# Pairing the turned tiles of two token blocks in the first layer, and moving their loads along

**Trace summary.** How to read it: one execution, slowest core, us unless ns; L and a number is a source line. 1 busy time by engine, 2 the same in 40 slices (tenths; PEclk the granted TensorE clock), 3 DMA queues, 4 the chain that set the end, 5 groups by cost and what they waited for, 6 DMA issues and landing times.

```text
span 1199.3 us, 18309 instructions
## 1 busy us (share of the span) xinstructions
PE 1166.6 (97%) x5806; PEld 934.7 (78%) x5807; DVE 404.8 (34%) x777; ACT 293.0 (24%) x506; POOL 186.8 (16%) x206
## 2 busy tenths in 40 slices
PE   6999998999999999999999999999999999999998
PEld 4666786787788888888888877888888888888887
DVE  4103543544233333333333334233333314233334
ACT  3212453521222222222222222121211112121211
POOL 2002166643500000000000002202020110202020
PEclk9999999999999999999999998999999999999999
DMA  9652589895432222222222223405031130404031
GB/s 322 238 217 95 203 312 339 297 308 158 141 115 79 87 79 79 87 79 79 87 79 81 85 79 114 175 1 175 0 125 50 49 126 0 175 0 175 0 130 45
DMA packets 69969, 151.84 MB, mean 127 GB/s; under 512 B 9233, under 2 KB 17937, under 8 KB 68146
## 3 DMA queue, kind: packets, MB, share of 16 engines
q1 hardware_dynamic: 57154, 111.57, 26.8%
q0 software_dynamic: 12784, 39.86, 9.5%
HBM read 88.74 MB, written 62.65 MB: 126 GB/s over the span
## 4 chain that ended last, share of the span: by engine, by line
PE 95%; DVE 2%; DMA 2%; ACT 1%; issue 1%; POOL 0%; SPq 0%; DVEq 0%; ACTq 0%; POOLq 0%
PE L L1374 8%; PE L L1375 8%; PE Rb L1376 7%; PE Rb L1374 7%; PE L L1376 7%; PE Rb L1375 7%; PE K L1374 5%; PE K L1376 5%; PE K L1375 5%; PE M L1374 5%; PE M L1375 5%; PE M L1376 5%; PE Rb L1475 3%; PE M L1402 2%; PE K L1721 2%; PE K L1678 2%
## 5 line engine op out<-in xcount | busy, mean ns | idle before, releaser
L752 POOL DMA_INDIRECT yb<-ys_d,pos_fix x64 | 61.2, 956 | 329.1 <-DVE xres L1323 311.1
L1374 PE MATMUL L<-weh,xgh 128*128 x260 | 107.2, 412 | 1.8 <-issue 1.8
L1374 PE MATMUL Rb<-weh,hTh 128*128 x256 | 106.5, 416 | 0.0
L1374 PE MATMUL K<-x1h,w13h 128*128 128x512 f32 x256 | 103.1, 403 | 3.0 <-DVE x1l L1354 3.0
L1275 DVE TENSOR_TENSOR xgl<-K,xgh 128x512 fp32r<-128x512 f32 x66 | 45.7, 693 | 171.6 <-ACT xgh L907 171.6
L1376 PE MATMUL K<-x1h,w13l 128*128 128x512 f32 x256 | 102.2, 399 | 0.0
L1374 PE MATMUL M<-w2h,gTh 128*128 128x512 f32 x256 | 101.6, 397 | 0.5 <-DVE gTl L462 0.5
L1375 PE MATMUL K<-x1l,w13h 128*128 128x512 f32 x256 | 102.1, 399 | 0.0
L1375 PE MATMUL L<-wel,xgh 128*128 x260 | 101.9, 392 | 0.0
L1375 PE MATMUL M<-w2l,gTh 128*128 128x512 f32 x256 | 101.6, 397 | 0.0
L1376 PE MATMUL L<-weh,xgl 128*128 x260 | 101.4, 390 | 0.0
(11 more groups left out here) (241 smaller groups left out, 2143.7 us busy)
## 6 DMA issues: line engine op xcount, KB each, us to landing
xr<-xs_d SPq DMA_DIRECT2D x68, 256.0 KB, 2.6
w2c<-in_L_cond_w_dram SPq DMA_DIRECT2D x8, 2048.0 KB, 8.4
ys_d<-yo SPq DMA_DIRECT2D x64, 256.0 KB, 2.0
xtok<-in_x_dram SPq DMA_DIRECT2D x32, 256.0 KB, 7.3
x_d<-x1tok SPq DMA_DIRECT2D x8, 1024.0 KB, 9.4
xres<-x_d SPq DMA_DIRECT2D x8, 1024.0 KB, 10.1
x1T_d<-xp SPq DMA_DIRECT2D x7, 1024.0 KB, 4.7
out_dram<-xres SPq DMA_DIRECT2D x7, 1024.0 KB, 4.8
```

The lines of the kernel that those rows point to most:

```text
L752: pool.indirect_dma_start(out=yb[:, c, :], out_offset=None, in_=ys_d, in_offset=bass.IndirectOffsetOnAxis(ap=pos_fix[:, c:c + 1].bitcast(U ...
L1374: mm(o, ah, bh_, start=start, stop=False)
```

**Starting point.**

- median of 3 runs: 1199.1 us (1198.54 to 1200.33)
- the profiled execution: its own time, its span: 1200.95 us, 1199.3 us
- TensorE busy: 1166.6 us, 97% of the span
- VectorE busy, ScalarE busy, GpSimd busy: 404.8 us, 293.0 us, 186.8 us
- chain that ended last: share of TensorE, VectorE, DMA, ScalarE: 95%, 2%, 2%, 1%
- granted TensorE clock, mean: 0.993
- the loop over blocks 3 to 7 in the span: about 127 to 231 us

**Computes.**

```python
# first layer, per block b
h     = gelu(layernorm(cond) @ w1 + b1)
x_a, x_b = split(h @ w2 + b2)                  # rank-8 factors of each block
layer = base_layer + einsum('bdr,bkr->bdk', x_a, x_b)
x     = x + (x + x @ layer)                    # x1 in the kernel
# second layer: mixture of experts with a shared branch
shared = silu(x @ w1) * (x @ w3) @ w2
s      = sigmoid(concat(x, t_emb) @ router_W)
combine = top-2 of (s + router_bias), normalised gates
routed  = sum over the 2 chosen of 8 experts of gate * (gelu(x @ W1e) @ W2e)
x      = x + (shared + routed) / 3
```

**Change tried.** In a block, tile 0 of x is turned after half 1 (before: 2), tile 1 after half 3 (before: 4), tiles 2 and 3 after halves 5 and 6 as before. In every block of the loop but block 4, the tiles of x1 are turned after halves 1, 3, 5 and 7 (before: 0, 1, 3 and 7). So three times in a block a tile of x and one of x1 stand directly behind one another, behind the same half. The loads of x in the sync engine's loop take the new halves too. `K_USES` is built from the same tables, so the order in which the two banks are used changes with them; the four loops of the engines change likewise.

```diff
-        X_AFTER = {2: 0, 4: 1, 5: 2, 6: 3}
+        X_AFTER = {1: 0, 3: 1, 5: 2, 6: 3}
 
         def t_after(b):
-            return {0: 0, 1: 1, 2: 2, 3: 3} if b == EARLY + 1 else {0: 0, 1: 1, 3: 2, 7: 3}
+            return {0: 0, 1: 1, 2: 2, 3: 3} if b == EARLY + 1 else {1: 0, 3: 1, 5: 2, 7: 3}
         LATE_AFTER = {4: 0, 5: 1, 6: 2, 7: 3}
...
                 for half in range(2 * KC):
                     if (b, half) in PIECE_AT:
                         load_piece(sp, PIECE_AT[b, half] + 1)
-                    if half in (2, 4, 5, 6) and b + 2 < NB:
-                        load_x(b + 2, (2, 4, 5, 6).index(half))
+                    if half in X_AFTER and b + 2 < NB:
+                        load_x(b + 2, X_AFTER[half])
```

**Outcome.** The kernel needs nearly the same time, 0.34% more.

The changed kernel takes 1204.08 us (median of 21 runs, 1201.56 to 1206.61), the kernel before 1200.56 us in as many (1196.35 to 1202.95). The ratio is 1.0034, with a 95% interval of 1.0024 to 1.0043: slower by about 4.1 us (2.9 to 5.2).

The account below looks back on a forecast made before the run. The prediction took TensorE to bound the loop and summed 2.4 + 0.7 - 0.1 us, with 0.4 absorbed by a later wait of the shared branch, to +2.6 us: 1201.7 us, range 1199.2 to 1203.8.

Parts of the forecast that it names:

- The wait moves to tile 3 of x and leaves 2.4 us more behind it: Block 6: tile 3 of x needs tile 2's bank, so TensorE waits earlier with more work left, 2.4 us later.
- the first wait of block 6, 1.60 us, would vanish and give nothing: Block 6, tile 1 of x: the 1.60 us wait vanishes because tile 0 is freed ahead of the cut.
- Pairing saves no TensorE time: Paired turns on TensorE: a turned tile costs 0.4 us alone or behind another; at most 0.1 us saved in all.
- New waits of 0.8 and 1.3 us in blocks 3 and 4: Blocks 3 and 4: VectorE frees tile 0 behind routing work; TensorE wants the bank about 0.8 and 1.3 us earlier.
- Nothing in front of piece 5 moves with the turns: Block 6: scatter landing at 198.2 us, piece 5's 8.9 us load and ScalarE's cut at 208.55 us stay unmoved.
- 0.7 us because the early waits push the scatter: Blocks 3 and 4: block 6's wait swallows most of the early waits; about 0.7 us pushes the scatter too.
- The sum, +2.6 us: Loop and shared branch: 2.4 + 0.7 - 0.1, and 0.4 absorbed by a later wait of the shared branch.
- The forecast direction, slower by over 0.2%: Whole kernel: slower by over 0.2% was given 0.50, within 0.2% 0.42, faster by over 0.2% 0.08.
- What was argued for the other side: Block 6: scatter and piece 5 land 3 us earlier as x's loads move ahead, 1198.8 us; within 0.2% had 0.42.

**Why the prediction was wrong, and what in it held.**

**The outcome and its cause.** The change makes the kernel slower by 0.34% (0.24 to 0.43%), 1204.08 us against 1200.56. A block's base product is a row of 8 halves of 6 matmuls each; between them TensorE turns tiles of x, the input, and of x1, the first layer's result, through two shared banks. The main cause is where one long wait of TensorE falls in this program. In block 6, ScalarE and VectorE, which work in order, sit before the cut of a weight piece whose load lands near 209 us, and everything they owe TensorE comes after it. Six kernels were traced, and in the five that have the wait it ends 3.04 or 3.05 us after ScalarE starts on that piece, wherever it stands. In the old order it stood at the last turned tile of the block, and 21.60 us of program followed until the shared branch. With x1's tile 2 moved from half 3 to half 5, tile 3 of x takes the bank of tile 2 of x, which is cut only behind the piece. The wait then falls before half 7, and 23.99 us follow. Moving x1's turns alone gave this loss entire (ratio to before 1.0027, 23.99 us behind the wait, no new wait elsewhere), and moving x's turns alone gave none (0.9995, 21.26 us behind it). Putting x1's turns back in block 6 alone gave back only about half (1201.93 us, ratio 1.0016, 22.24 us behind the wait); why not more is open. With the piece cut behind half 7 instead of half 4, the long wait was gone and the paired kernel took 1199.86 us, the time of before.

**The wait moves to tile 3 of x and leaves 2.4 us more behind it: held.** 23.99 less 21.60 is 2.39 us. That the first wait of block 6, 1.60 us, would vanish and give nothing also held: the second grew from 4.54 to 6.93 us.

**Pairing saves no TensorE time: held.** A tile of x1 directly behind one of x starts 0.44 us after it (153.44 and 153.88 us in the changed kernel), and the base product follows as it did before.

**New waits of 0.8 and 1.3 us in blocks 3 and 4: held** (0.84 and 1.25 us). They come from VectorE, which has the routing work ahead of the cut of tile 0. They cost little, since block 6 waits for a load in any case: with x's turns alone moved, 1.5 us of such waits stand in the trace and the time is that of before.

**Nothing in front of piece 5 moves with the turns, but 0.7 us because the early waits push the scatter: the size came out, the mechanism failed.** The long wait ended 0.67 us later in the loop, but not because of the scatter. The changed kernel's VectorE came to the cut of piece 4 at 197.74 us and did not wait for the scatter at all, and piece 5's load even began 0.6 us earlier. The load itself took 10.19 us against 8.86. Over the six traces it took 8.9 to 11.3 us. Two of these kernels, the changed one and the one with the late cut, have the same program up to half 4 of block 6. Their loads began 70.38 and 70.44 us after block 3's first product and took 10.19 and 10.59 us. So much of this term may be chance differences between single traces; why the trace of before has the shortest load is open.

**The sum, +2.6 us: right for the stages it adds up, and the step that failed.** The prediction added up the loop and the shared branch and put everything behind them, and the clock, at nothing, without a reason. For its own stages it is right: +3.06 us in the loop and -0.33 us in the shared branch (a wait of 0.5 us there shrank to 0.2), 2.7 us together. The 21 runs give +4.1 us, with a lower end of 2.9. What the sum lacks goes with TensorE's granted clock. In the traces, the stage from the first expert's GELU to ScalarE's next cut of x1 (at 719.89 us before, 724.27 us after) runs the same instructions in every kernel. It took 415.0 us before and 416.6 us in the changed kernel, whose clock was 0.91 over its first 20 us against 1.00. Of the six traces four had that low stretch and took 416.6 to 417.0 us, two did not and took 414.9 and 415.0 us. The pair of traces hides this, because the trace of before lost 2.7 us in its last stage in the same way. In the runs, the mean granted clock was 0.988 to 0.993 in 23 executions of the changed kernel and 0.988 to 0.996 in 35 of the one before, timed later beside the experiments; it was 0.989 or less in 9 and in 1 of them, and 0.994 or more in none and in 9. At an equal clock the changed kernel is slower by 2.2 us (0.993, means of 5 and 6 executions), 3.1 us (0.991, 6 and 6) and 1.9 us (0.990, 3 and 9), near the sum; the rest of the 4.1 us goes with the lower clock. This is a correlation: in which stretches the runs lost the clock was not recorded, and whether the new order causes it is open.

The number was off by 2.4 us (1201.7 against 1204.08, with 1203.8 as the upper end of the range). Of these, 1.5 us are the level of before, a median of three runs where 21 give 1200.56 us, and the rest is what the sum lacks. The forecast direction, slower by over 0.2%, came true.

**What was argued for the other side** was a load of piece 5 that lands 3 us earlier. It began earlier and landed 0.7 us later in the loop (209.23 against 208.52 us).

**The clock behind the long wait.** Behind every long wait of block 6 TensorE's granted clock stands at its lower level, 1.2 GHz (mean share 0.66 from 211 to 216 us before, 0.55 after). Matmuls of 512 columns start 0.43 us apart, before and after alike, until about 215.4 us, and 0.23 us apart from there on. The Trainium skill, "TensorE: Matmul & The Clock Gate", section "What's actually happening", says: "the default state is throttled, and activity releases the throttle." The traces agree. For this one wait the prediction left the clock out rightly: a wait of 4.54 us already cost the low clock before. How long it lasts is not quite constant, though. With the old order restored in block 6 alone, the wait ended at 213.00 us and the matmuls stayed 0.43 us apart until 217.7 us, which made the stretch behind it 22.24 us long, against 21.60 before.

**What to carry to other kernels.**

When an engine must wait for something that its program cannot hasten, such as a load that is issued late, the cost of the wait depends on what still stands behind it: pull independent work ahead of it, and check for any new order of two shared banks which tile takes the bank of which. Here, removing a wait ahead of that one gained nothing, and waits added ahead of it cost little. In an engine that runs in order, put the operation that waits for a transfer behind the ones that free buffers for the busiest engine; here moving one weight cut by three halves gave back 4.2 us, as much as the rearranged turns had cost. Whether it would also speed up the kernel before was not tried. And before a change is priced by its own stage, compare the granted clock of the stages behind it: one low stretch there moved 1.6 us or more.

**What was not expected of the hardware.**

The load of one weight piece (128 x 1024 float32, 512 KB), issued among scatters, took 8.86 us in one trace and 9.97 to 11.27 us in the five others. Issuing it up to 1.1 us earlier after the loop's start (69.9 to 71.0 us) did not make it land earlier: the load issued last, at 71.0 us, landed first. The DMA engines are 91% busy from 157 to 211 us in both traces, before and after, as the windows of the changed kernel show:

```profile
157.20:211.00 53.80, 48.17 (x266) 39.36 (x266) 18.35 (x56) 23.11 (x41) 35.28 (x40) 0.98 0.91 335
```

Stages whose instructions and order are the same in both kernels differed by 1.6 and 2.7 us between single traces, as much as the effect under study. Each time the longer one had the low clock in its first 20 us (0.91 and 0.83 against 1.00), behind waits of TensorE that are as long in the other trace (1.7 and 1.8 us, 3.0 and 3.0 us).
